# One-hots and running counts with the bucket innermost, and two rows of offsets in one table

**Profiler page.** How to read it: one execution, slowest core, us unless ns; L and a number is a source line. 1 busy time by engine, 2 the same in 40 slices (tenths; PEclk the granted TensorE clock), 3 DMA queues, 4 the chain that set the end, 5 groups by cost and what they waited for, 6 DMA issues and landing times.

```text
span 1149.4 us, 17987 instructions
## 1 busy us (share of the span) xinstructions
PE 846.8 (74%) x4274; PEld 619.1 (54%) x4274; DVE 739.7 (64%) x1940; ACT 413.2 (36%) x1010; POOL 598.6 (52%) x646
## 2 busy tenths in 40 slices
PE   0676799964766666766667777777777776699997
PEld 0553799842433333433444455455545542499997
DVE  7999888823544444444446567656666686677776
ACT  0540899912222222222213222222222235655553
POOL 2381444436666665556665666656666612634442
PEclk9889899977888888888888888888888897699999
DMA  7120000013332332222232333323322620200000
GB/s 219 37 78 0 1 0 0 0 46 92 87 87 87 87 87 87 82 82 82 82 87 83 88 86 87 88 75 86 89 82 83 84 26 0 82 20 23 23 23 26
DMA packets 36740, 73.66 MB, mean 64 GB/s; under 512 B 9012, under 2 KB 21737, under 8 KB 36713
## 3 DMA queue, kind: packets, MB, share of 16 engines
q0 software_dynamic: 21312, 58.22, 18.9%
q1 hardware_dynamic: 15400, 15.13, 4.1%
HBM read 66.85 MB, written 6.48 MB: 64 GB/s over the span
## 4 chain that ended last, share of the span: by engine, by line
PE 55%; DVE 16%; issue 13%; DVEq 7%; another core or an unknown queue 5%; DMA 2%; POOL 0%; ACT 0%; SPq 0%; POOLq 0%; ACTq 0%
PE bank L1398 18%; PE bank L1562 12%; PE bank L1365 8%; DVE X L1037 4%; PE bank L1416 4%; PE bank L1485 2%; DVEq L1060 2%; DVE SEL L1029 2%; PE bank L1422 2%; PE bank L1488 1%; DVE SC L874 1%; DMA X<-in_x 1%; PE bank L1531 1%; DVEq L1015 1%
## 5 line engine op out<-in xcount | busy, mean ns | idle before, releaser
L530 POOL DMA_INDIRECT RING<-xg_rows,SIX x444 | 421.0, 948 | 272.8 <-issue 111.4
L1398 PE MATMUL bank<-RING,SEL 128*128 128x256 f32 x888 | 314.5, 473 | 208.2 <-DVE X L1037 148.6
L1037 DVE TENSOR_TENSOR X<-bank,X 128x256 f32 x444 | 188.5, 424 | 287.7 <-remote 141.5
L1398 PEld LDWEIGHTS bank<-RING,SEL 128*128 128x128 f32 x888 | 166.4, 222 | 335.4 <-issue 317.0
L1029 DVE TENSOR_SCALAR SEL<-iota,SLO,SW 128x128 f32<-128x128 f32 x444 | 160.9, 363 | 7.1 <-issue 7.0
L1365 PEld LDWEIGHTS bank<-OI,AS 128*128 128x128 f32 x832 | 97.6, 196 | 14.9 <-DVE AS L994 9.7
L1365 PE MATMUL bank<-OI,AS 128*128 128x128 f32 x832 | 97.8, 279 | 9.1 <-DVE AS L994 9.1
L518 POOL TENSOR_TENSOR AS<-LH,EPC 128x832 f32<-128x832 f32 x32 | 50.0, 1582 | 88.9 <-DVE LH L986 88.9
L624 ACT ACTIVATE LD<-iota,LANE 128x128 f32<-128x128 f32 x208 | 62.5, 387 | 43.5 <-DVE LANE L974 43.1
L800 ACT ACTIVATE HF<-bank,FB 128x256 f32<-128x256 f32 (+1 forms) x104 | 49.8, 479 | 62.0 <-PE bank L1562 59.4
L661 ACT COPY XT<-bank 128x256 f32<-128x256 f32 x25 | 8.1, 375 | 175.7 <-remote 171.0
(11 more groups left out here) (254 smaller groups left out, 1549.4 us busy)
## 6 DMA issues: line engine op xcount, KB each, us to landing
RING<-xg_rows,SIX POOLq DMA_INDIRECT x444
X<-in_x SPq DMA_DIRECT2D x1, 3200.0 KB, 13.5
xg_rows<-XGS SPq DMA_DIRECT2D x12, 256.0 KB, 2.1
out<-YO SPq DMA_DIRECT2D x24, 128.0 KB, 1.7
FW<-in_exp_w SPq DMA_DIRECT2D x4, 512.0 KB, 4.8
QKVW<-in_qkv_wT SPq DMA_DIRECT2D x1, 768.0 KB
GW<-in_gnn_wT SPq DMA_DIRECT2D x1, 256.0 KB, 13.6
W<-in_mix_w1T SPq DMA_DIRECT2D x1, 256.0 KB
```

Source lines behind the costliest of these rows:

```text
L530: pool.indirect_dma_start(RING[:, at, :], None, xg_dram, bass.IndirectOffsetOnAxis(ap=SIX[:, c:c + 1], axis=0)).then_inc(gathered[at // HA ...
L1037: V.tensor_tensor(xt, bank[6 + s][:, 0:C], xt, ALU.add).then_inc(x_added[s], 1)
L1398: T.matmul(bank[6 + s][:, 0:C], SEL[:, k, :], RING[:, h * HAND + k, :], start=True, stop=True).then_inc(chunk_mm[s], 1)
```

**Old kernel.**

| | before |
|---|---|
| median of 3 runs | 1147.66 us (1139.65 to 1152.51) |
| profiled execution, its own time | 1151.29 us |
| span of that execution | 1149.4 us |
| PE busy | 846.8 us (74%) |
| DVE busy | 739.7 us (64%) |
| POOL busy | 598.6 us (52%) |
| ACT busy | 413.2 us (36%) |
| chain that ended last, by engine | PE 55%, DVE 16%, issue 13% |

**Computes.**

```python
xn = _layernorm(x)
msgs = edge_val[:, None] * xn[edge_col]                 # 53125 edges
gnn = segment_sum(msgs, edge_row, 3125) @ W.T + b
x = x + gnn + mix(xn)
x = x + ffn(_layernorm(x))                              # 2 of 8 experts
```

**Patch.** OH and SC change from (bucket, column) to (column, bucket). The one-hots and the counts of one bucket are therefore written, and the one-hots read by the counts, at a step of 25 elements of 2 bytes; the ranks of a group, its product and the operands of TensorE are contiguous with the bucket innermost. The two tables TAB0 and TAB1, each added with a product of its own by a matrix whose partition 0 is one, become one table TAB: partition 0 holds the first, partition 1 the second, and one product adds both.

```diff
-        OH = sb("OH", [P, TILES, EK], bf16)
-        SC = sb("SC", [P, TILES, EK], bf16)
+        OH = sb("OH", [P, EK, TILES], bf16)
+        SC = sb("SC", [P, EK, TILES], bf16)
...
-        PRD = sb("PRD", [P, 2, TILES, GC])
+        PRD = sb("PRD", [P, 2, GC, TILES])
...
-                    chain.mark(V.tensor_scalar(OH[:, bass.ds(b, 1), :].rearrange("p a k -> p (a k)"), EBF[:, :],
+                    chain.mark(V.tensor_scalar(OH[:, :, bass.ds(b, 1)].rearrange("p k a -> p (k a)"), EBF[:, :],
                                                iota[:, bass.ds(b, 1)], None, ALU.is_equal))
...
-            chain.settle()
             dve.wait_ge(pool_const, 1)
+            chain.link(V.tensor_scalar(row1x128[:, :], ident[:, 1:2], float(P), None, ALU.mult))
...
-                V.tensor_tensor_scan(SC[:, bass.ds(b, 1), :].rearrange("p a k -> p (a k)"), RESTART[:, :],
-                                     OH[:, bass.ds(b, 1), :].rearrange("p a k -> p (a k)"), 0.0,
+                V.tensor_tensor_scan(SC[:, :, bass.ds(b, 1)].rearrange("p k a -> p (k a)"), RESTART[:, :],
+                                     OH[:, :, bass.ds(b, 1)].rearrange("p k a -> p (k a)"), 0.0,
                                      ALU.mult, ALU.add).then_inc(counted, 1)
...
-            chain.mark(V.tensor_copy(TAB0[:, :, :], gb(QLI)))
+            chain.mark(V.tensor_scalar(QLM[:, :, :], gb(QLI), ident[:, 0:1], None, ALU.mult))
...
-            V.tensor_scalar(flat(TAB1), flat(LOFF), float(P), None, ALU.mult).then_inc(tables_ready, 1)
+            V.scalar_tensor_tensor(out=flat(TAB), in0=flat(LOFF), scalar=row1x128[:, 0:1], in1=flat(QLM),
+                                   op0=ALU.mult, op1=ALU.add).then_inc(tables_ready, 1)
...
-                    V.tensor_tensor(PRD[:, s, :, :], bank[4 + s][:, 0:TILES * GC].rearrange("p (b k) -> p b k", k=GC),
-                                    OH[:, :, at(s)], ALU.mult).then_inc(rank_read[s], 1)
+                    V.tensor_tensor(PRD[:, s, :, :], bank[4 + s][:, 0:TILES * GC].rearrange("p (k b) -> p k b", k=GC),
+                                    OH[:, at(s), :], ALU.mult).then_inc(rank_read[s], 1)
...
-                    chain.mark(V.tensor_reduce(SLOT[:, at(s)], PRD[:, s, :, :].rearrange("p b k -> p k b"), AX.X, ALU.add))
+                    chain.mark(V.tensor_reduce(SLOT[:, at(s)], PRD[:, s, :, :], AX.X, ALU.add))
...
-            last_k = SC[:, :, :].rearrange("p b (g k) -> p b g k", k=GC)[:, :, :, GC - 1]
+            last_k = SC[:, :, :].rearrange("p (g k) b -> p b g k", k=GC)[:, :, :, GC - 1]
...
-                T.matmul(ps, onesb[:, :], SC[:, :, at], start=True, stop=False)
-                T.matmul(ps, from_here[:, :], OH[:, :, at], start=False, stop=False)
-                T.matmul(ps, row0[:, :], tab(TAB0), start=False, stop=False)
-                T.matmul(ps, row0[:, :], tab(TAB1), start=False, stop=True).then_inc(rank_done[s], 1)
+                T.matmul(ps, onesb[:, :], SC[:, at, :], start=True, stop=False)
+                T.matmul(ps, from_here[:, :], OH[:, at, :], start=False, stop=False)
+                T.matmul(ps, rows01[:, :], TAB[:, bass.ds(G, 1), :].to_broadcast([P, GC, TILES]), start=False, stop=True).then_inc(rank_done[s], 1)
```

More of the change, by code:

```diff
@@ L80, in gps_layer_program @@
         from_here = sb("from_here", [P, P], bf16)
-        row0 = sb("row0", [P, P], bf16)
+        rows01 = sb("rows01", [P, P], bf16)
         zeros = sb("zeros", [P, P])
@@ L148, in gps_layer_program @@
         RSG = sb("RSG", [P, NG, TILES])
-        TAB0 = sb("TAB0", [P, NG, TILES], bf16)
-        TAB1 = sb("TAB1", [P, NG, TILES], bf16)
+        TAB = sb("TAB", [P, NG, TILES], bf16)
+        QLM = sb("QLM", [P, NG, TILES])
+        row1x128 = sb("row1x128", [P, 1])
         DC = sb("DC", [P, NG, TILES])
@@ L462, in _ @@
             pool.tensor_copy(iota[:, :], iota_i[:, 0:P]).then_inc(iota_ready, 1)
-            for m in (ident, ones, zeros, onesb, from_here, row0, hmask):
+            for m in (ident, ones, zeros, onesb, from_here, rows01, hmask):
                 chain.mark(pool.memset(m[:, :], {"ident": 0.0, "zeros": 0.0, "from_here": -1.0}.get(m.name, 1.0)))
@@ L476, in _ @@
                                           base=0, pattern=[[-1, P]], channel_multiplier=1))
-            chain.mark(pool.affine_select(out=row0[:, :], in_=row0[:, :], compare_op=ALU.is_ge, fill=0.0,
-                                          base=0, pattern=[[0, P]], channel_multiplier=-1))
+            chain.mark(pool.affine_select(out=rows01[:, :], in_=rows01[:, :], compare_op=ALU.is_ge, fill=0.0,
+                                          base=1, pattern=[[0, P]], channel_multiplier=-1))
             for base, cm, hs in ((0, 1, -HD), (HD - 1, -1, HD)):
@@ L1343, in rank @@
                 ps = bank[4 + s][:, 0:TILES * GC]
-                tab = lambda m: m[:, bass.ds(G, 1), :].rearrange("p g (b o) -> p (g b) o", o=1).to_broadcast([P, TILES, GC])
-                T.matmul(ps, onesb[:, :], SC[:, :, at], start=True, stop=False)
-                T.matmul(ps, from_here[:, :], OH[:, :, at], start=False, stop=False)
-                T.matmul(ps, row0[:, :], tab(TAB0), start=False, stop=False)
-                T.matmul(ps, row0[:, :], tab(TAB1), start=False, stop=True).then_inc(rank_done[s], 1)
+                T.matmul(ps, onesb[:, :], SC[:, at, :], start=True, stop=False)
+                T.matmul(ps, from_here[:, :], OH[:, at, :], start=False, stop=False)
+                T.matmul(ps, rows01[:, :], TAB[:, bass.ds(G, 1), :].to_broadcast([P, GC, TILES]), start=False, stop=True).then_inc(rank_done[s], 1)
             with pe.Fori(0, NG // 2) as g:
```

**After the run.** The kernel now needs 2.9% more time.

| | before | after |
|---|---|---|
| median | 1148.52 us (10 runs) | 1180.19 us (10 runs) |
| range | 1139.65 to 1160.51 | 1174.69 to 1188.35 |
| profiled execution, its own time | 1151.29 us | 1180.95 us |
| its span | 1149.4 us | 1179.2 us |

The change makes the kernel slower: ratio 1.0288, 95% interval 1.0252 to 1.0324, which is 31.7 us on the medians and 29.8 us on the two spans.

The account below looks back on a forecast made before the run. VectorE's serial chain was taken to set the pace. Sums -7, one-hots +3.7, tables +1 and counts +1.5 gave about -1 us, so 1147 us, range 1138 to 1160 with 8 chances in 10.

Parts of the forecast that it names:

- a good chance of no change: Whole kernel: within 1% of the time before, chance 0.74; faster by over 1% 0.12, slower by over 1% 0.14.
- VectorE's serial chain sets the pace where the change acts: Where the change acts: VectorE's work is one serial chain up to the slots, hardly waiting in the rank loop.
- TensorE's removed product is worth nothing: Rank loop: TensorE's third of four products per group, removed by the change, is hidden and gains nothing.
- The gain of the sums: Rank loop: the sum over buckets, bucket innermost, falls from 706 to about 480 ns; 32 give back 7 us.
- The tables, at most 1 us more: Table stage: at most one more operation like the 1145 ns one, 1 us.
- The one-hot "at 0.5 us": One-hots: stepped write 0.5 us instead of 321 ns; 25 add 4.5 us, 0.8 hidden, 3.7 us remain.
- The counts "only 0 to 3 us" more: Counts: at 1086 ns already slower per element than any stepped row, so all together add 0 to 3 us.
- The way to a slower end that was named: Stepped writes at 2.2 ns per element: one-hots 14 us, counts 10 us more, ending near 1166 us; slower by over 1% 0.14.

**Why the prediction was wrong.**

The prediction was 1147 us, 1138 to 1160, with a good chance of no change; the kernel took 1180.19 us against 1148.52, a ratio of 1.0288. The main cause is that VectorE now writes single bf16 elements 50 bytes apart. That took the one-hots from 6.1 to 24.3 us and the stage of the counts from 27.0 to 49.3 us, and both lie in one serial chain. With the one-hots alone written contiguously in the new layout the kernel took 1167.35 us, 1.0175 of the kernel before instead of 1.0288. With both stepped writes taken away and the one-hots left with the bucket innermost, the ratio to the kernel before on the same chip was 0.9987, interval 0.9956 to 1.0018.

- That VectorE's serial chain sets the pace where the change acts: right. VectorE was busy for 47.5 of the 49.3 us of the counts and 26.6 of the 27.2 us of the rank loop, and the start of the sort moved by 31.7 us, from 115.5 to 147.2, which the end followed by 29.8 in the profiled spans.
- TensorE's removed product is worth nothing: right. In the rank loop only the two sums of a round (two groups of columns) became shorter, from 1.25 to 0.83 us; the time of the two products stayed at 0.8.
- The gain of the sums, 7 us from 706 to about 480 ns: right. They took 481 ns and the loop lost 6.7 us.
- The tables, at most 1 us more: right, the stage changed by -0.2 us.
- The one-hot "at 0.5 us": the first step that failed. It was priced by a cast that reads 4-byte elements at a step, at 1.07 ns each, but the one-hot writes 2-byte elements at a step. It took 0.97 us in the kernel and 0.98 by itself, 2.3 ns per element, against 0.25 us for a one-hot written contiguously and 0.50 us for one that only reads at that step. So 25 of them cost 18.3 us more instead of 4.5, and the statistics started 16.1 us later instead of 3.7.
- The counts "only 0 to 3 us" more: the step that failed by most. The argument was that a count, at 2.6 ns per element, is slower than any stepped row and so would hide the step. For its read that holds: a count that reads at the step and writes contiguously took the same 1.0 us. The write is not hidden: it adds 0.97 us to a count measured by itself (six went from 5.6 to 11.4 us) and 0.9 us in the kernel (20 went from 20.3 to 38.1 us), so the stage of 25 grew by 22.3 us. No row of the trace before showed a 2-byte write at a wide step on VectorE; the stepped rows that the argument went by, the cast and the sum, were both reads.
- The way to a slower end that was named, stepped writes at 2.2 ns per element, was the right mechanism with 14 us for the one-hots (16.1 measured). Its count term of 1 ns per element, 10 us, was less than half of what was measured, 22.3 us, and its 1166 us fell short mainly for that.

The Trainium skill's page "Vector Engine (DVE) Microarchitecture Reference", section 5.2 "Measured stream behaviour on trn2", says that a port streams at the full rate only in runs of at least two adjacent 4-byte words. For streams of 4-byte words it has 2.50 to 2.51 ns per column where the destination alone steps by 24 words each element. The write at 25 bf16 agrees in size, with 2.3 ns per element for a one-hot and 2.3 ns added per element of a count measured by itself; the count's read at that step does not lose anything here. In the length of the runs the measurement differs, and it decides: runs of one 4-byte word (two bf16) with hops of 100 bytes took 0.27 us for 416 elements, against 0.25 contiguous.

The Trainium skill's page "SBUF — State Buffer", section "Specifications (TRN2)", says that lines are of 16 bytes and want two accesses each for full bandwidth. For the writes of one-hots the traces agree in part: a step of 16 bytes, one access to a line, took 0.95 us for 416 elements, nearly the 0.98 of 48 and 50 bytes, and a step of 8 bytes, two accesses to a line, 0.52 us, which is still twice the 0.25 of contiguous ones. A count that read one element to a line took the 0.93 us of a contiguous one.

**What to carry to other kernels.**

When a layout is turned so that its reader becomes contiguous, the writer takes the step: count the elements on each side, and price a stepped write from a stepped write of the same element size, or measure it. Here 32 sums of 325 elements gained 6.7 us, while 25 one-hots and 25 counts of 416 elements lost 38 us of the chain. The slow count hid a stepped read, but that was no ground for it to hide a stepped write. Where the turned layout is wanted, let an operation write it contiguously, as with the one-hots that compare all buckets at once: 11.6 instead of 24.3 us, though still above the 6.1 us of the old layout.

**What the runs showed of the hardware.**

- A running count of 416 bf16 on VectorE takes 0.93 us contiguous, 0.93 with its data read 50 bytes apart, and 1.9 us when written 50 bytes apart, whether or not the read is stepped too.
- One-hots of 416 bf16 written in runs of two adjacent elements with hops of 100 bytes took 1.6 us for six, nearly the 1.5 of contiguous ones; single elements 50 bytes apart took 5.9.
- Where TensorE read the one-hots or the counts with a step of 832 bytes between neighbouring columns, that product of 325 columns took 0.53 to 0.56 us at the granted clock 0.50, the lower of its two levels (1.2 of 2.4 GHz), and still 0.52 to 0.53 us at 1.00. A product with contiguous operands took 0.24 to 0.27 us at 0.50 and about 0.15 at 1.00.
- The rank loop began at the granted clock 0.50 in the kernel before and in the change, and rose to 1.00 after 4 to 7 us (mean 0.91 and 0.93). With the one-hots or the counts alone put back into the old layout, one operand stepped, it stayed at 0.50 over the whole loop of 39.1 and 36.0 us. With both stepped writes taken away, the counts again read at a step, it rose after some 23 us (mean 0.67; that run was on another chip). So a stepped operand went with a late or missing rise, and why was not tried.
